# Pooled attention of a fused two-layer kernel: when the new queries are split, which table ScalarE holds for logarithm and exponential, and when two low parts are taken

**Trace summary.** How to read it: one execution, slowest core, us unless ns; L and a number is a source line. 1 busy time by engine, 2 the same in 40 slices (tenths; PEclk the granted TensorE clock), 3 DMA queues, 4 the chain that set the end, 5 groups by cost and what they waited for, 6 DMA issues and landing times.

```text
span 3102.4 us, 38046 instructions
## 1 busy us (share of the span) xinstructions
PE 3012.5 (97%) x13984; PEld 2465.5 (79%) x13984; DVE 1864.7 (60%) x2642; ACT 1181.2 (38%) x2552; POOL 1111.3 (36%) x742
## 2 busy tenths in 40 slices
PE   8988999999999999999999999799999999999997
PEld 7766888888878888888888888678888888888886
DVE  5888533333589999999999999842222222222225
ACT  5445221221256666666666666221211111211110
POOL 6676332222234444444444444212322222322221
PEclk9999999999999999999999999899999999999999
DMA  3000110000122222222222222210010000010001
GB/s 127 1 21 21 43 40 22 21 21 8 51 86 68 59 69 58 69 59 72 72 69 58 69 59 72 65 61 21 24 39 21 21 21 21 21 42 21 1 1 55
DMA packets 61850, 135.39 MB, mean 44 GB/s; under 512 B 9184, under 2 KB 9568, under 8 KB 60512
## 3 DMA queue, kind: packets, MB, share of 16 engines
q1 hardware_dynamic: 61664, 132.95, 14.0%
HBM read 90.71 MB, written 8.65 MB: 32 GB/s over the span
## 4 chain that ended last, share of the span: by engine, by line
PE 91%; DVE 5%; POOL 2%; issue 1%; ACT 1%; DMA 0%; SPq 0%; POOLq 0%; DVEq 0%; ACTq 0%
PE A L44 7%; PE A L45 7%; PE B L44 7%; PE A L46 7%; PE B L45 7%; PE B L46 7%; PE S L46 6%; PE S L44 6%; PE S L45 6%; PE OP L44 5%; PE OP L46 5%; PE OP L45 5%; PE T L44 2%; PE T L1083 2%; PE T L45 2%; PE T L46 2%
## 5 line engine op out<-in xcount | busy, mean ns | idle before, releaser
L581 POOL TENSOR_TENSOR ffn_in_lo<-ffn_inner,ffn_in_hi 128x512 fp32r<-128x512 f32 x192 | 250.9, 1307 | 1124.2 <-ACT ffn_in_hi L577 1124.2
L577 ACT ACTIVATE ffn_in_hi<-ffn_inner 128x512 fp32r<-128x512 f32 x192 | 121.3, 633 | 575.4 <-DVE ffn_inner L593 372.9
L44 PE MATMUL S<-xT_hi,ffn_w_hi 128*128 128x512 f32 x768 | 304.0, 396 | 0.0
L45 PE MATMUL S<-xT_lo,ffn_w_hi 128*128 128x512 f32 x768 | 303.7, 395 | 0.0
L46 PE MATMUL S<-xT_hi,ffn_w_lo 128*128 128x512 f32 x768 | 303.7, 395 | 0.0
L593 DVE TENSOR_TENSOR ffn_inner<-B,ffn_gated 128x512 f32<-128x512 f32 x64 | 44.2, 691 | 300.9 <-PE B L46 293.4
L593 DVE TENSOR_TENSOR ffn_inner<-S,ffn_gated 128x512 f32<-128x512 f32 x64 | 44.2, 691 | 299.9 <-PE S L46 299.4
L1622 POOL TENSOR_TENSOR lag_rnorm<-lag_norm,minus_half 128x8 f32<-128x8 f32 x64 | 105.5, 1648 | 304.2 <-DVE lag_norm L1880 304.2
L44 PE MATMUL B<-xT_hi,lag_w_hi 128*128 128x512 f32 x512 | 209.0, 408 | 0.0
L44 PE MATMUL A<-xT_hi,lag_w_hi 128*128 128x512 f32 x512 | 207.8, 406 | 0.0
L45 PE MATMUL B<-xT_lo,lag_w_hi 128*128 128x512 f32 x512 | 202.9, 396 | 0.0
(11 more groups left out here) (392 smaller groups left out, 8068.3 us busy)
## 6 DMA issues: line engine op xcount, KB each, us to landing
lag_raw<-in_head_weights SPq DMA_DIRECT2D x64, 256.0 KB, 4.6
lag_b_row<-lag_b_scratch SPq DMA_DIRECT2D x64, 256.0 KB, 3.4
lag_rot_q<-lag_r SPq DMA_DIRECT2D x128, 128.0 KB, 2.4
lag_rot_k<-lag_r SPq DMA_DIRECT2D x128, 128.0 KB, 2.4
ffn_raw<-in_expert_gate SPq DMA_DIRECT2D x16, 512.0 KB, 3.6
ffn_raw<-in_expert_up SPq DMA_DIRECT2D x16, 512.0 KB, 4.6
ffn_raw<-in_expert_down SPq DMA_DIRECT2D x16, 512.0 KB, 5.4
ffn_raw<-in_dense_gate SPq DMA_DIRECT2D x8, 512.0 KB, 3.7
```

Of the source, the lines that this page charges most:

```text
L44: pe.matmul(out, lh, rh, start=first and k == 0, stop=False)
L45: pe.matmul(out, lh, rl, start=False, stop=False)
L577: act.activation(self.in_hi[t % 2][:, f, :], self.inner[f], ACT.Copy).then_inc(self.s_hhi, 1)
L581: pool.tensor_tensor(self.in_lo[t % 2][:, f, :], self.inner[f], f32(self.in_hi[t % 2][:, f, :]), ALU.subtract).then_inc(self.s_hlo, 1)
```

**Timings so far.**

- median of three runs: 3103.7 us
- profiled execution, its time: 3104.22 us
- profiled execution, its span: 3102.4 us
- PE busy: 3012.5 us (97%)
- DVE, ACT, POOL busy: 60%, 38%, 36%
- chain that ended last, PE's share: 91%
- 99.3 to 167.4 us (one batch), PE / DVE / ACT / POOL busy: 60.78 / 58.20 / 31.23 / 47.62 us
- 167.4 to 235.6 us (the next), the same: 60.82 / 53.55 / 31.23 / 46.33 us

**Reference program.**

```python
def _L0_attn_ref(hidden_states, ...):
    h = layernorm(hidden_states) * ln_g + ln_b
    query, keys, values = lin(h, Wq, bq), lin(h, Wk, bk), lin(h, Wv, bv)
    qw = jnp.exp(lin(query, Wqa, bqa) * scale)
    qw = qw / jnp.cumsum(qw, axis=1)
    pooled_query = jnp.cumsum(qw * query, axis=1)
    mixed_keys = pooled_query * keys
    kw = jnp.exp(lin(mixed_keys, Wka, bka) * scale)
    kw = kw / jnp.cumsum(kw, axis=1)
    pooled_keys = jnp.cumsum(kw * mixed_keys, axis=1)
    return pooled_keys * values
...
x = L0_attn_hidden_states
x = _layernorm(x + _L0_attn_ref(x, ...))      # touched by the change
x = _layernorm(x + _L0_ffn_ref(x, ...))       # dense gate, up, down; its start overlaps
x = _layernorm(x + _L1_attn_ref(x, ...))
x = _layernorm(x + _L1_ffn_ref(x, ...))
return x
```

**Patch.** ACT now splits all four queries of the next batch right after the last two exponentials of the ka gate, ahead of the second pair of inverses, instead of after them. POOL takes the four low parts of the queries after the first two gains, then the other two gains, and then the four results; before, all four gains came first, and low parts and results alternated in pairs. Ahead of the last batch's ka gate ACT loads the table set that has both logarithm and exponential. In the same gate two of DVE's pieces of the dense layer (a product chunk and two low parts of transposed tokens) stand ahead of the second pair's reciprocals instead of behind them.

```diff
--- before.py
+++ after.py
@@ -1343,10 +1343,13 @@
                 for m in range(KC):
                     pooled.key(act, 0, m)
 
-                def softmax(kind, b):
+                def softmax(kind, b, split=None):
                     for pair in PAIRS:
                         for m in pair:
                             pooled.exponential(act, kind, b, m)
+                        if split is not None and pair == PAIRS[1]:
+                            for m in range(KC):
+                                pooled.query_high(act, split, m)
                         pooled.inverses(act, kind, b, pair)
 
                 for b in range(BATCH - 1):
@@ -1362,9 +1365,7 @@
                         pooled.mixed_high(act, b, m)
                     for m in range(KC):
                         pooled.query(act, b + 1, m)
-                    softmax("ka", b)
-                    for m in range(KC):
-                        pooled.query_high(act, b + 1, m)
+                    softmax("ka", b, b + 1)
                     for m in range(KC):
                         pooled.key(act, b + 1, m)
 
@@ -1384,6 +1385,7 @@
                 dense.inner_hi(act, 0, 0, 0)
                 dense.silu(act, 0, 0, 1)
                 dense.inner_hi(act, 0, 0, 1)
+                act.preload_act_table_set("natural_log_exp_and_others")
                 softmax("ka", last)
                 dense.silu(act, 0, 1, 0)
                 turn0.high(act, 2, (0, 1))
@@ -1556,13 +1558,14 @@
                         pooled.first_root(pool, b + 2)
                     if b:
                         norm0.root(pool, b - 1)
+                    pooled.gain(pool, "ka", b, 0)
+                    pooled.gain(pool, "ka", b, 1)
                     for m in range(KC):
-                        pooled.gain(pool, "ka", b, m)
-                    for pair in PAIRS:
-                        for m in pair:
-                            pooled.query_low(pool, b + 1, m)
-                        for m in pair:
-                            pooled.result(pool, "ka", b, m)
+                        pooled.query_low(pool, b + 1, m)
+                    pooled.gain(pool, "ka", b, 2)
+                    pooled.gain(pool, "ka", b, 3)
+                    for m in range(KC):
+                        pooled.result(pool, "ka", b, m)
 
                 last = BATCH - 1
                 for m in range(KC):
@@ -1782,9 +1785,9 @@
                 dense.chunk(dve, 0, 1, 0)
                 turn0.low(dve, 2, (0, 1))
                 pooled.totals(dve, "ka", last, (0, 1))
-                pooled.reciprocals(dve, "ka", last, (2, 3))
                 dense.chunk(dve, 0, 1, 1)
                 turn0.low(dve, 2, (2, 3))
+                pooled.reciprocals(dve, "ka", last, (2, 3))
                 pooled.gained(dve, "ka", last, (2, 3))
                 pooled.totals(dve, "ka", last, (2, 3))
                 dense.add(dve, 0, 0, ENDS)
```

**Effect.** New time over old: 0.9960, so close to no change.

The changed kernel takes 3091.41 us (median of six runs, 3089.98 to 3093.21) against 3103.74 us before (six runs, 3103.13 to 3104.63): 12.3 us less, ratio 0.9960 with a 95% interval of 0.9947 to 0.9973. The profiled execution took 3089.98 us, its span is 3088.2 us. From the page of the kernel after: span, busy time of each engine, and the engines' shares of the chain that ended last.

A forecast was written before the change was run, and what follows sets the result against it. The prediction took PE to bound the kernel. Savings of 6 + 6 + 1 us in the three turns and 2.5 us in the last gate summed to 15.5 us, so 3088 us, range 3081 to 3096.

The forecast's parts named there:

- PE bounds the kernel: Whole kernel: PE sets the time and stands still at a few places where the change acts.
- the wait for low parts and the slower clock behind it: Next batch's qa product: three PE waits, 19.7 us, for POOL's query low parts; clock 0.84 costs 2.3 us more; both go.
- up to 26.6 us are at stake: Next batch's qa product: 19.7 us of waits plus 3 x 2.3 us of slow clock, not all reaching the end.
- the new wait at the features' last low part: Next features' last low part from POOL: PE gets a new wait of 1 to 3 us there.
- 6 us are saved in each of the first two turns: First two turns: PE comes 7.2 to 9.7 us sooner, less a new wait of 1 to 3 us; 6 us saved each.
- DVE's chain about 5 us sooner: DVE's chain, with POOL's results behind it: about 5 us sooner through shorter hand-overs to ACT.
- 1.2 us of slack: Next features' last low part: it ended at 201.50 us for a matmul at 202.66 us.
- the way to the other side: Turns: POOL's low parts slow DVE's scans, 1 us lost per turn, last gate's 2.5 us kept; 3104 us, no separate chance.
- the third turn gives 1 us: Third turn: dequantisation fills DVE's idle time, so only 1 us is saved.
- the last gate gives 2.5 us: Last gate: four 1.28 us table loads go and PE's 5.25 us wait for low parts shortens; 2.5 us saved.
- The order of DVE's adds: Last gate: DVE's residual adds, which PE needs next, come only 2 to 3 us sooner.

**Why the prediction came out near, and which step of it was off.**

The main cause of the 12.3 us: before, PE stood still three times, 19.7 us in all, for the low parts of the next queries, because POOL took them behind all four gains and in turns with the results; and it ran more slowly behind each wait (behind the second, 54 matmuls took 14.55 us at a granted clock of 0.84, where 55 take 12.48 us at 1.00 now). With the high parts sooner on ACT and the low parts sooner on POOL, and nothing else changed, these waits were gone and the kernel took 3093.53 us against 3104.74 us, 11.2 us less. ACT's order by itself gave nothing (3103.90 us against 3104.74 us, the 19.7 us untouched); POOL's order by itself was not run, so how the gain divides between the two is not shown. The change of table and the two low parts by themselves took the median from 3104.74 to 3101.68 us, with an interval up to a ratio of 1.0000; the last gate was 1.5 us shorter in the trace.

Forecast were 3088 us and a sum of 15.5 us; measured were 3091.41 us and 12.3 us, inside the range of 3081 to 3096 us. By its interval the gain may be anything from 8.4 to 16.4 us, so the time alone does not part the two; the stretches of the traces (three turns and the last gate, 12.14 us in all) show which terms were off. That the sum was off by only 3.4 us of these is in part luck: the first two turns gave 3.3 us too little and the last gate 1.9 us, while the third turn gave 1.8 us more than forecast. Step by step:

- That PE bounds the kernel, and that the wait for low parts and the slower clock behind it would go: right. In the three turns the granted clock went from 0.95 to between 0.97 and 1.00.
- That up to 26.6 us are at stake but the chain of DVE and POOL lets only a part through: right. The forecast put the new wait at the features' last low part. In the kernel after PE waited 1.1 us there in the first turn and not at all in the second, but 10.4 us in the three turns at the values' product, for ACT's exponentials that free the banks. This second place was not foreseen. It was not the cause either: with these exponentials moved ahead the 10.4 us vanished; instead PE waited 3.4 us for the features' low parts and 2.6 us for ACT's evictions of the features in the first two turns and 5.3 us for DVE's low parts of the tokens in the third, and the time was 3091.25 us. When the features' low part was then taken sooner as well, turns 1 and 2 fell by 2.03 and 1.99 us, and the kernel took 3087.90 us against 3105.68 us for the kernel before on that chip.
- That 6 us are saved in each of the first two turns: this is the step that was off. Measured were 3.76 and 4.97 us. The forecast had DVE's chain about 5 us sooner and 1.2 us of slack behind it. In the traces the gate's first two sums ended, counted from the turn's first exponential, after 31.80 and 34.26 us before the change and after 28.98 and 30.07 us now: 2.8 and 4.2 us sooner. The slack gave the rest, 0.9 and 0.8 us. The shift was too large in the forecast because POOL's new order puts its work beside DVE's scans: the second pair of sums took 3.38 and 4.13 us where it had taken 2.33 us, and the first pair of the next gate, which now follows at once and runs beside POOL's results, took 4.40 and 4.42 us where it had taken 2.46 us. The balance in the first and second turn, 2.7 and 4.1 us: 4.65 and 4.69 us of idle time in front of these sums went, the slower pairs took 3.0 and 3.8 us of that back, and quicker neighbours gave 1.1 and 3.2 us (above all the last two products with the gain, which in the second turn ran with POOL idle in 1.28 us where they had taken 3.43 us, and the pair of totals before them, 3.43 us where it had taken 4.45 us). The forecast named this slowing only as the way to the other side, with 1 us per turn, and left it out of the sum. With POOL's low parts cut to an eighth the second pair came back to 2.4 us and the kernel took 3082.56 us against 3105.68 us before; DVE's 21 instructions from the second turn's first refinement to these sums, with no idle time in either kernel, took 20.54 us instead of 23.37 us.
- That the third turn gives 1 us: 2.79 us were measured. DVE came to the dequantisation 1.4 us sooner (25.62 us after the turn's first exponential, not 27.02 us), and behind it both exponentials stood ready, so that its two sums took 2.33 us from start to end and not 3.67 us (0.33 us of that was idle time, and the second sum had taken 2.12 us beside POOL's gain): 1.3 us more.
- That the last gate gives 2.5 us: 0.62 us in the trace. The order of DVE's adds was judged rightly: they came 3.06 us sooner, counted from the gate's first exponential. But now PE waits 4.46 us for them in one piece, after a wait of only 1.07 us, and the twelve matmuls behind it ran at the low clock: 5.28 us, where the same twelve took 2.85 us before. So 2.4 of the 3.06 us went back. Before, PE had run slowly behind its long wait as well, but that stood ahead of the first twelve matmuls of this product, which took 4.3 us then and 3.0 us now; that time was hidden in front of DVE's adds.

The rows of the third point, from turn 1. The kernel before, its second pair of sums and the first two sums of the next gate:

```profile
83.98 2.33 DVE L362 TENSOR_TENSOR_SCAN pool_res<-pool_ones,pool_expw 128x512 f32<-128x512 f32 x2
...
105.17 1.23 DVE L362 TENSOR_TENSOR_SCAN pool_mixed<-pool_ones,pool_expw 128x512 f32<-128x512 f32 x1 [3.12 <-ACT pool_expw L279]
107.93 1.23 DVE L362 TENSOR_TENSOR_SCAN pool_mixed<-pool_ones,pool_expw 128x512 f32<-128x512 f32 x1 [1.53 <-ACT pool_expw L279]
```

The same in the kernel after:

```profile
83.61 3.38 DVE L362 TENSOR_TENSOR_SCAN pool_res<-pool_ones,pool_expw 128x512 f32<-128x512 f32 x2
...
101.58 4.40 DVE L362 TENSOR_TENSOR_SCAN pool_mixed<-pool_ones,pool_expw 128x512 f32<-128x512 f32 x2
```

The two rows of the last point, the twelve matmuls in the kernel before and in the kernel after (there with the first of the next product, as the 13th); the third number from the right is the granted clock, 1.00 in the first and 0.50 in the second, which is 2.4 GHz and 1.2 GHz:

```profile
314.40:317.20 2.80, 2.79 (x12) 2.33 (x13) 1.25 (x2) 0.00 (x0) 1.69 (x2) 1.00 0.03 6
```

```profile
299.40:304.80 5.40, 5.32 (x13) 4.16 (x14) 1.31 (x3) 0.00 (x0) 1.73 (x2) 0.50 0.27 62
```

The shared table did what it should: the gate's five loads of 1.28 us each became one, at the place of the first. The Trainium skill, ScalarE: Activation LUTs, section Table sets: the hidden batching unit, says that logarithm and exponential need one load if the set that has both is active; this trace agrees, with ACT's instructions down from 2552 to 2548.

**What to carry to other kernels.**

Where four engines hand small pieces round a loop, the longest wait in the trace names the order that is worth changing, but what it brings is the shift of the next slowest chain plus its slack; work that out from the chain's own rows, with each piece priced beside its new neighbour and not beside its old one. A new wait tells where the fast engine meets the loop first, not what sets its length: remove it alone and see whether the turns get shorter. And a long wait that is moved within a stage can take the slow clock behind it along, as here in the last gate.

**What was not expected of the hardware.**

- Equal waits of TensorE were followed by different stretches at the low clock. At the same place, ahead of the same twelve matmuls of the last gate, a wait of 4.46 us in the changed kernel was followed by 5.28 us for the twelve and one of 4.45 us, with the table and the two low parts alone, by 4.45 us; the last gates took 36.53 and 35.69 us. In the two kernels with the gate's exponentials ahead of its inverses the waits there were 4.16 and 4.17 us and the last gates 35.69 and 36.50 us. In turn 3, with waits of 5.45 us in the changed kernel and 5.48 us with the queries' order alone, PE was busy for 64.39 and 65.75 us with the same 298 matmuls. A difference of about 1 us between two single profiles can come from this alone.
- The slowing between DVE and POOL goes both ways: four low parts of 128x512 took 6.89 us on POOL beside the scans and 5.03 us where DVE was idle, while a pair of scans went from 2.32 to 4.13 us.
